# Attention masks: from a TensorE product to a fused VectorE add, negate, store and minimum

## The diff under test

The mask product is gone, and the masks stay in SBUF as two float32 tiles of 111 rows (causal and other images, other images alone). For each head one VectorE operation reads the scores from PSUM and the mask from SBUF, adds them, multiplies by -1, writes the negated sum to `probs` in SBUF, and keeps the row's minimum, which is the negated row maximum. ScalarE's exponential then reads and writes `probs` in place with scale -1. The score banks are released by these operations, not by the exponentials.

```diff
-        maskb = sb("maskb", [P, 2, QH, GW], BF16)
-        masku = sb("masku", [P, GW], BF16)
+        maska = sb("maska", [P, 2, GW])
...
                     if u >= 1:
-                        pe.wait_ge(s_exp[l], 2 * QH * u)
-                    for r in range(2):
-                        bank4 = BS[r][0:nt, 0:QH * GW].rearrange("p (h n) -> p h n", h=QH)[:, :, 0:nt]
-                        rows = slice(r * DH, r * DH + MASK_ROWS)
-                        pe.matmul(bank4, masku[rows, 0:nt], maskb[rows, l, :, 0:nt], start=True, stop=False,
-                                  skip_group_check=True)
+                        pe.wait_ge(s_max[l], 2 * QH * u)
                     for i in range(QH):
                         for r in range(2):
...
-                                           start=False, stop=(i == QH - 1), skip_group_check=True)
+                                           start=True, stop=True, skip_group_check=True)
...
                 def exps(q):
-                    act.wait_ge(s_max[l], q + 1)
-                    if q >= 4:
-                        act.wait_ge(t_mm[l], q - 3)
                     for i in range(QH):
                         k = QH * (q % 4) + i
+                        act.wait_ge(s_max[l], QH * q + i + 1)
                         nc.scalar.activation(probs[0:nt, q % 4, i * GW:i * GW + nt],
-                                             BS[q % 2][0:nt, i * GW:i * GW + nt], ACT.Exp,
-                                             bias=negmax[0:nt, k:k + 1],
+                                             probs[0:nt, q % 4, i * GW:i * GW + nt], ACT.Exp,
+                                             bias=negmax[0:nt, k:k + 1], scale=-1.0,
                                              accum_out=sums[0:nt, k:k + 1]).then_inc(s_exp[l], 1)
...
-            def build_masks():
-                dve.wait_ge(mats_in, 64)
-                nc.vector.tensor_copy(masku[:, :], maskf[:, 2, :]).then_inc(masks, 1)
-                for l in range(2):
-                    for i in range(QH):
-                        ins = nc.vector.tensor_copy(maskb[:, l, i, :], maskf[:, l, :])
-                ins.then_inc(masks, 1)
...
                 def row_max(q):
                     dve.wait_ge(s_mm[l], q // 2 + 1)
-                    k = QH * (q % 4)
-                    nc.vector.tensor_reduce(
-                        negmax[0:nt, k:k + QH],
-                        BS[q % 2][0:nt, 0:QH * GW].rearrange("p (h n) -> p h n", h=QH)[:, :, 0:nt], AX_X, ALU.max,
-                        negate=True).then_inc(s_max[l], 1)
+                    if q >= 4:
+                        dve.wait_ge(t_mm[l], q - 3)
+                    for i in range(QH):
+                        k = QH * (q % 4) + i
+                        nc.vector.tensor_tensor_reduce(
+                            probs[0:nt, q % 4, i * GW:i * GW + nt], BS[q % 2][0:nt, i * GW:i * GW + nt],
+                            maska[0:nt, l, 0:nt], -1.0, BIG, ALU.add, ALU.min,
+                            negmax[0:nt, k:k + 1]).then_inc(s_max[l], 1)
```

More of the change, by code:

```diff
@@ L135, in vit_tower @@
         logT = ffs[0:GROWS, :, :].rearrange("p s n -> p (s n)")[:, 0:T]
-        maskf = probsT[:, 1, 0:3 * GW].rearrange("p (l n) -> p l n", l=3)
         b1row = ffs[0:BL + 1, :, :].rearrange("p s n -> p (s n)")[:, 0:FF]
@@ L169, in vit_tower @@
         params = sem("params")
-        masks = sem("masks")
         b1_ready = sem("b1_ready")
@@ L524, in _ @@
                     sp.dma_start(ident[:, :], ident_in).then_inc(mats_in, 16)
-                    sp.dma_start(maskf, mask_in).then_inc(mats_in, 16)
+                    sp.dma_start(maska[:, :, :], mask_in).then_inc(mats_in, 16)
                     sp.dma_start(b1row[0:1, :], b1_in).then_inc(mats_in, 16)
@@ L739, in scores @@
                     if u == 0:
-                        pe.wait_ge(masks, 2)
                         pe.wait_ge(mats_in, 64)
@@ L1162, in low_quarter @@
                                         ALU.subtract).then_inc(dve_split if k == SPLITS - 1 else dve_part, 1)
-            def build_masks():
-                dve.wait_ge(mats_in, 64)
-                nc.vector.tensor_copy(masku[:, :], maskf[:, 2, :]).then_inc(masks, 1)
-                for l in range(2):
-                    for i in range(QH):
-                        ins = nc.vector.tensor_copy(maskb[:, l, i, :], maskf[:, l, :])
-                ins.then_inc(masks, 1)
             def set_h(c):
                 for dc in range(KD):
-                    if c == 1 and dc == 1:
-                        build_masks()
                     dve.wait_ge(emb_mm, KD * c + dc + 1)
@@ L1324, in row_max @@
                     dve.wait_ge(s_mm[l], q // 2 + 1)
-                    k = QH * (q % 4)
-                    nc.vector.tensor_reduce(
-                        negmax[0:nt, k:k + QH],
-                        BS[q % 2][0:nt, 0:QH * GW].rearrange("p (h n) -> p h n", h=QH)[:, :, 0:nt], AX_X, ALU.max,
-                        negate=True).then_inc(s_max[l], 1)
+                    if q == 0:
+                        dve.wait_ge(mats_in, 64)
+                    if q >= 4:
[6 more added lines that the diff above has]
+                            negmax[0:nt, k:k + 1]).then_inc(s_max[l], 1)
                 def invert_sums(q):
@@ L1676, in layout @@
     t = np.arange(GW)
[L1677 to L1681, removed]
+    r = np.arange(P)[:, None]
+    other = t[None, :] // TOK != r // TOK
+    late = t[None, :] > r
     a["b1"] = i["L0_ffn_b1"].reshape(1, FF)
     a["ident"] = np.eye(P, dtype=np.float32)
-    rows3 = np.stack([np.where(late | other, -1e30, 0.0), np.where(other, -1e30, 0.0),
-                      np.where(u, 1.0, 0.0)], axis=1).astype(np.float32)
-    a["mask"] = np.concatenate([rows3, rows3], axis=0)
+    a["mask"] = np.stack([np.where(late | other, -1e30, 0.0), np.where(other, -1e30, 0.0)], axis=1).astype(np.float32)
     return {f"in_{k}": np.ascontiguousarray(v) for k, v in a.items()}, col
```

## The program it belongs to

```python
h = _L0_tok_ref(x, ...)                                  # 32 x 37 x 256
h = h + _L0_attn_ref(_layernorm(h), wq, wk, wv, wo)
h = h + _L0_ffn_ref(_layernorm(h), ...)
h = h + _L1_attn_ref(_layernorm(h), Wq, Wk, Wv, Wo, bo)
h = h + _L1_ffn_ref(_layernorm(h), ...)

# in an attention
scores = einsum('bhse,bhte->bhst', q, k) / 8.0
scores = where(causal_mask, -1e9, scores)                # layer 0 only
weights = softmax(scores, axis=-1)
heads = einsum('bhst,bhte->bhse', weights, v)
```

## The kernel as it stood

| what | us |
|---|---|
| time, median of 3 runs (957.35 to 958.52) | 957.4 |
| profiled execution, its own time | 958.55 |
| its span in the trace | 956.8 |
| PE busy | 922.3 (96%) |
| DVE busy | 575.1 (60%) |
| ACT busy | 546.1 (57%) |
| POOL busy | 155.6 (16%) |

### Profiler output for the unedited kernel

One profiled execution on the slowest core, in us unless ns is written; L12 is line 12 of the kernel. 1 busy time (PEld: TensorE's weight loads), 2 busy tenths in 40 slices (PEclk: granted clock), 3 DMA queues, 4 the chain that ended last, 5 costly groups with the idle time before them and its releaser, 6 DMA issues.

```text
span 956.8 us, 18575 instructions
## 1 busy us (share of the span) xinstructions
PE 922.3 (96%) x7105; PEld 857.4 (90%) x7105; DVE 575.1 (60%) x1251; ACT 546.1 (57%) x1571; POOL 155.6 (16%) x173
## 2 busy tenths in 40 slices
PE   5999999999898999999999999999999999999997
PEld 5878888888877878888889999999999999999997
DVE  4666574758999574765656778544364534554333
ACT  4665464637675754655654745665566646565442
POOL 0232121311000221221210000620111101111012
PEclk9999999999999999999999999999999999999999
DMA  9310000001100210000002011202020111100001
GB/s 332 132 47 1 1 2 1 2 2 45 45 1 1 88 45 1 2 1 1 2 1 89 1 46 48 85 1 89 2 88 1 46 45 45 45 1 1 1 14 39
DMA packets 8796, 34.46 MB, mean 36 GB/s; under 512 B 642, under 2 KB 5122, under 8 KB 5380
## 3 DMA queue, kind: packets, MB, share of 16 engines
q1 hardware_dynamic: 8708, 33.28, 9.7%
HBM read 32.06 MB, written 1.22 MB: 35 GB/s over the span
## 4 chain that ended last, share of the span: by engine, by line
PE 47%; issue 33%; DVE 9%; POOL 6%; ACT 3%; DMA 1%; POOLq 0%; SPq 0%; DVEq 0%; ACTq 0%
PE D L579 17%; PE O L579 11%; POOL h L363 4%; PE T L766 4%; PE O L780 4%; PE S L755 3%; PE S L579 3%; PE D L601 2%; PE S L749 1%; PE O L695 1%; POOL h L375 1%; DVE probsT L1341 1%; PE T L637 1%; PE T L624 1%; DMA raw<-in_x 1%
## 5 line engine op out<-in xcount | busy, mean ns | idle before, releaser
L1584 DVE TENSOR_TENSOR hid<-work,hid 128x300 fp32r<-128x300 f32 (+1 forms) x256 | 135.2, 555 | 179.4 <-ACT hid L1133 179.3
L579 PE MATMUL O<-hid,wslot 128*128 128x300 f32 (+3 forms) x1680 | 239.9, 301 | 0.0
L579 PEld LDWEIGHTS O<-hid,wslot 128*128 128x128 f32 x1680 | 232.4, 188 | 0.6
L579 PE MATMUL D<-xn,wslot 128*128 128x300 f32 (+3 forms) x1368 | 220.9, 307 | 0.0
L579 PEld LDWEIGHTS D<-xn,wslot 128*128 128x128 f32 x1368 | 197.5, 189 | 3.7
L1129 ACT ACTIVATE work<-D,prm 128x300 f32<-128x300 f32 (+1 forms) x128 | 66.4, 519 | 167.8 <-PE D L579 167.5
L1024 ACT ACTIVATE probs<-S,negmax 111x111 f32<-111x111 f32 (+1 forms) x352 | 117.5, 359 | 53.8 <-DVE negmax L1326 53.6
L558 POOL TENSOR_TENSOR probs<-probs,rsum 111x444 f32<-111x444 f32 (+1 forms) x88 | 80.9, 920 | 368.9 <-DVE rsum L1334 368.9
L579 PE MATMUL S<-xn,wslot 128*128 128x300 f32 (+3 forms) x864 | 134.1, 302 | 0.0
L579 PEld LDWEIGHTS S<-xn,wslot 128*128 128x128 f32 x864 | 123.4, 189 | 0.1
L363 POOL TENSOR_TENSOR h<-h,work 128x300 f32<-128x300 f32 (+1 forms) x56 | 49.3, 900 | 284.3 <-DVE work L1603 284.3
(11 more groups left out here) (179 smaller groups left out, 1160.6 us busy)
## 6 DMA issues: line engine op xcount, KB each, us to landing
raw<-in_moe SPq DMA_DIRECT2D x16, 1024.0 KB, 4.8
raw<-in_attn SPq DMA_DIRECT2D x7, 1024.0 KB, 4.8
work<-in_x SPq DMA_DIRECT2D x2, 1008.0 KB, 8.4
w2f<-in_attn SPq DMA_DIRECT2D x1, 1024.0 KB, 12.5
raw<-in_ffn SPq DMA_DIRECT2D x1, 1024.0 KB, 4.8
w2f<-in_ffn SPq DMA_DIRECT2D x1, 1024.0 KB, 5.1
raw<-in_x SPq DMA_DIRECT2D x2, 504.0 KB, 6.0
out<-h SPq DMA_DIRECT2D x3, 300.0 KB, 2.8
```

Source lines behind the costliest of these rows:

```text
L579: mm = pe.matmul(psum, a, b, start=(first and k == 0), stop=(k == 3 * n - 1))
L1584: nc.vector.tensor_tensor(moe_hid(s, 1), moe_g(s)[:, 0:w], moe_hid(s, 0).bitcast(F32), ALU.subtract).then_inc(m_hid, 1)
```

## A guess before measuring

TensorE's program order was taken to bound the attention stages. 35 units losing 0.6 us each (21 us), less 9 gaining 0.39 us each (3.5 us), gave about +17 us: 974 us, range 952 to 990 us.

## Timing with the edit

New time over old: 0.9962, so close to no change.

| | before | after |
|---|---|---|
| time, median, us | 957.98 | 954.33 |
| lowest to highest of 5 runs, us | 957.35 to 958.52 | 953.11 to 954.82 |
| ratio of after to before, with its 95% interval | | 0.9962, 0.9949 to 0.9974 |
| span of the profiled execution, us | 956.8 | 952.9 |

The change makes the kernel faster by 0.38%, 3.6 us (2.5 to 4.9 us by the interval). The forecast was 974 us.

The account below looks back on a forecast made before the run.

Parts of the forecast that it names:

- 35 x 1.0 = 35 us lost through VectorE: In 35 of 44 units, value products start about 1.4 - 0.4 = 1.0 us later, against 0.39 us gained.
- TensorE's program order bounds the attention stages: Attention stages: TensorE sets the time in program order; other engines matter where they make it wait.
- The mask pair is worth its 0.39 us of busy time, 17 us in all: TensorE: two mask products side by side, 17.2 us for 88, so 0.39 us for each of 44 units.
- A fused operation every 0.33 us, so 1.4 us more for a unit: VectorE: 0.33 us from one to the next, 1.3 us per set of four, 1.4 us more for two sets.
- The value products wait for VectorE, with 0.43 us of room: Value products wait for VectorE's second transposed-weight copy; 0.43 us idle ahead of the reciprocal; their start moves out 1.0 us.
- the forecast's way of counting: Value products move out by up to 6 x 0.195 = 1.2 us in some 35 of 44 units: about 41 us.
- The other side, 942 us with operations every 0.2 us: VectorE: no separate accumulator read, two sets cost 0.4 us more, nearly all 17 us kept, about 942 us; faster 0.17.
- Casts and earlier release worth little: Removed mask casts and earlier release of the score banks are worth little; no size given.

Follow-up runs that it names:

- the vector part alone: Kernel before with mask products kept; fused operations add zeros, store and keep the minimum, exponentials in place: 958.41 us, ratio 1.0006 (0.9996 to 1.0016).

## Looking back

### Why the prediction was wrong

**The main cause.** The kernel became faster because TensorE sets the time of the attention stages and was relieved of a little work that VectorE had room to take over. With the mask products alone left out the kernel was 4.5 us faster (ratio 0.9953, 0.9938 to 0.9968); with the vector part alone it was as fast as before (1.0006, 0.9996 to 1.0016). Together that is the 3.6 us measured, within the intervals, and in the traces the two attentions are 4.2 us shorter. The forecast's sum had two terms, and both were too large: it took 44 x 0.39 = 17 us gained on TensorE, where 4.5 us were, and 35 x 1.0 = 35 us lost through VectorE, where 0.6 us were.

**TensorE's program order bounds the attention stages: right.** Taking a pair of mask products out, or putting a second one in, moved the time by 4.5 us down and 6.7 us up, 0.10 and 0.15 us for each unit on average; in one plain unit's trace the pair holds the engine for 0.14 and 0.18 us.

**The mask pair is worth its 0.39 us of busy time, 17 us in all: wrong, by a factor of 2.6 to 3.9.** Left out, it gave 44 x 0.10 us by the time and 0.14 us in a unit of the trace; doubled, it cost 44 x 0.15 us. The rows of products that follow each other overlap: the mask's rows last 0.40 us, but the scores began 0.24 us after the mask, and without the mask in front their own stretch, from their start to the transposes, grew from 0.87 to 0.97 us. The trace of the kernel before already held a much better price, those 0.24 us from start to start, 44 x 0.24 = 10.6 us; with both kernels measured, TensorE's total busy time tells it, which fell by 4.0 us and not by 17.2. The Trainium skill's "Perfetto Trace Analysis", section "Identifying the Most-Contended Engine", calls matmul busy share no good measure of how close TensorE is to its peak, because pipelined instructions look smaller in the trace. In this trace overlap misled the other way for one group, 17.2 us of rows against 4.0 us of the engine. The Trainium skill's "TensorE: Matmul & The Clock Gate", section "Wait — 56ns, not 53.3ns?", gives back-to-back products N columns / 2.4 GHz + 2.5 ns; for 444 columns that is an estimate of 0.19 us. The trace agrees: with each mask pair issued twice the second pair, two products side by side at a granted clock of 1.00 (2.4 GHz), held the engine for 0.18 us.

**A fused operation every 0.33 us, so 1.4 us more for a unit: wrong, and this step turned the sign.** They come every 0.195 us. The price was taken from another operation that keeps a count, 0.305 us and an accumulator read of 0.083 us, with too little overlap: here an operation lasts 0.27 us and the read 0.08 us, but the next operation starts 0.07 us before the one ahead of it ends, beside the read. In the plain unit a set of four takes 0.78 us to the start of what follows, where the reduction took 112.91 - 112.35 = 0.56 us. That is 0.4 us more for two sets, and VectorE had idled 0.43 us ahead of the reciprocal there.

**The value products wait for VectorE, with 0.43 us of room: right in the mechanism, but not the whole path.** The room was there and was used up: the idle time ahead of the reciprocals fell from 19.4 to 2.7 us. In the plain unit VectorE's second copy of transposed weights, which the value products wait for, still started 2.48 us after the first transposes, against 2.46 us before, and 0.04 us after TensorE's own second transposes ended. With three fused operations of four issued twice, a set takes 1.4 us, near the 1.3 us that the forecast reckoned with, and that copy starts 118.38 - 114.93 = 3.45 us after the first transposes. The kernel then took 30.1 us more than the changed one at a granted clock of 1.00, and 34.8 us more by the medians, with three of its four runs at lower clocks; the forecast's way of counting gave 41 us for that run. More than half of TensorE's idle time for copies there lay ahead of the second transposes (16.8 us) and not of the value products (12.4 us). So had the operations cost what was assumed, the kernel would have become slower, as forecast, in part by a wait that the forecast did not name.

**The other side, 942 us with operations every 0.2 us: its condition came true and its time did not.** It had the pitch (though the accumulator read exists, it hides), and the sets did fit into the idle time; it fell short because it kept the 17 us for the mask pair.

**Casts and earlier release worth little: as far as shown, right.** Leaving out the mask products alone kept the old release and gained 4.5 us. In the trace of the kernel before, TensorE's idle time ahead of the mask products, 8.3 us in all, ended in ScalarE's copies of projections and never in the exponentials that released the banks. The earlier release was not run by itself. In the changed kernel the first scores start 0.47 us earlier, but in the two runs that keep the casts, one with the vector part alone and one with the mask products twice, they start 1.23 and 0.78 us earlier as well, so nothing can be put down to the casts.

**What is left open.** At the end of the first attention VectorE also splits weights for the next stage and has no room: TensorE's longest wait for transposes there grew from 0.48 to 0.81 us. In the feed-forward stretch after it the profiled execution loses another 0.5 us, but its granted clock reads 0.79 from 240 to 248 us, between its two levels, 1.00 (2.4 GHz) and 0.50 (1.2 GHz), where the kernel before has 1.00. TensorE had been busy for 2.19 of the 4 us from 240 to 244. The run with the vector part alone has such a dip too (0.86); the run with the mask products left out has the same 2.19 of 4 us and no dip. Whether the dip is a consequence of the change or chance was not tested.

### What to carry to other kernels

Price a small matmul by how much later it makes the next one start (0.24 us by the trace before, 0.10 to 0.18 us as measured here), or by the engine's total busy time in both kernels, and not by the busy time of its own group: here that was 17.2 us for some 4.5 us of kernel time. Price a run of short VectorE operations by the distance of their starts, and set it against the idle time that the program order leaves at that place (0.43 us here); below it some 0.4 us more in each unit cost 0.6 us in all, and 6 x 0.195 = 1.17 us more in each unit cost 30.1 us, 0.68 us for each of 44 units. When both sides of a trade are estimates from neighbouring rows, the sign is only as sure as the worse of the two.

### What the runs showed of the hardware that was not expected

The fused add, scale, store and minimum of 111 x 111 float32 from PSUM to SBUF runs every 0.195 us, with its accumulator read of 0.08 us hidden beside the next one. The Trainium skill's "VectorE: DVE Perf Modes", section "The TRN2 errata — SBUF-src ops pay a fixed extra latency per instruction", puts a float32 add of two tensors at (N + 151) / 0.96 ns, compared there at 512 and 2048 elements; for 111 that is an estimate of 0.273 us. The trace is near it for the duration (0.267 us, with one of the two tensors in PSUM), while the distance of the starts is 0.07 us shorter than the duration.

The exponentials read from SBUF in place and not from PSUM took 372 ns instead of 359 ns, and their accumulator reads 187 ns instead of 215 ns, so that the two together hardly changed. The distance of their starts did: the eight exponentials of the plain unit start from 113.01 to 115.31 us in the kernel before, every 0.33 us, and from 111.65 to 114.26 us in the kernel after, every 0.37 us. The first of them starts earlier, 0.32 us after VectorE's first operation of the unit and not 0.66 us, and with the vector part alone the kernel took only 0.6 us more.
